# A graph layer and routed experts: tables from three and four groups, and expert tiles 0 and 1 in the last graph slots

**Profile.** How to read it: one execution, slowest core, us unless ns; L and a number is a source line. 1 busy time by engine, 2 the same in 40 slices (tenths; PEclk the granted TensorE clock), 3 DMA queues, 4 the chain that set the end, 5 groups by cost and what they waited for, 6 DMA issues and landing times.

```text
span 572.2 us, 16082 instructions
## 1 busy us (share of the span) xinstructions
PE 519.6 (91%) x4773; PEld 491.2 (86%) x4774; DVE 465.8 (81%) x1207; ACT 394.2 (69%) x912; POOL 321.7 (56%) x305
## 2 busy tenths in 40 slices
PE   1679879999999886999999999999999999999991
PEld 1559876877778886999999999999999999999991
DVE  5999997677778779788888888788887887888870
ACT  3999602665566455587887887887887877877861
POOL 6001010037777774788888697545956644655675
PEclk9999879999999979799999999999999999999996
DMA  3930028259974472576665565534654553544544
GB/s 68 270 126 2 2 61 283 83 165 311 311 250 168 139 252 84 113 161 132 127 115 96 98 107 85 92 69 64 109 85 74 89 86 67 89 74 79 98 51 52
DMA packets 58190, 68.50 MB, mean 120 GB/s; under 512 B 12963, under 2 KB 44909, under 8 KB 58014
## 3 DMA queue, kind: packets, MB, share of 16 engines
q0 software_dynamic: 20736, 27.13, 27.6%
q1 hardware_dynamic: 37406, 40.78, 25.7%
HBM read 31.52 MB, written 36.34 MB: 119 GB/s over the span
## 4 chain that ended last, share of the span: by engine, by line
PE 60%; DVE 14%; POOL 10%; issue 7%; DMA 5%; ACT 1%; POOLq 1%; DVEq 0%; ACTq 0%; SPq 0%
POOL routed L526 9%; PE bank L1287 9%; PE bank L1288 9%; PE bank L1289 9%; PE bank L1306 7%; PE bank L1307 7%; PE bank L1305 7%; DVE arena L755 6%; PE bank L1274 4%; PE bank L1241 3%; PE bank L1207 2%; DMA out_dram<-arena,y_row 2%; DVE arena L759 2%; DMA xg<-routed 1%; DMA arena<-in_dst_dram 1%
## 5 line engine op out<-in xcount | busy, mean ns | idle before, releaser
L553 POOL DMA_INDIRECT out_dram<-arena,y_row x104 | 180.7, 1738 | 30.8 <-issue 28.1
L668 ACT ACTIVATE hbuf<-bank,b1cur 128x256 f32<-128x256 f32 (+1 forms) x224 | 97.8, 463 | 70.9 <-PE bank L1289 70.9
L526 POOL DMA_INDIRECT routed<-arena,dest x98 | 103.1, 1053 | 75.2 <-DVE dest L893 45.6
L1287 PE MATMUL bank<-xth,w1cur 128*128 128x256 f32 (+1 forms) x448 | 128.8, 288 | 9.1 <-DVE xtl L1044 9.1
L1289 PE MATMUL bank<-xth,w1cur 128*128 128x256 f32 (+1 forms) x448 | 127.7, 285 | 0.0
L1288 PE MATMUL bank<-xtl,w1cur 128*128 128x256 f32 (+1 forms) x448 | 127.6, 285 | 0.0
L1305 PE MATMUL bank<-w2h,hth 128*128 x432 | 126.1, 292 | 0.2 <-DVE htl L1055 0.2
L1306 PE MATMUL bank<-w2l,hth 128*128 x432 | 121.5, 281 | 0.0
L1307 PE MATMUL bank<-w2h,htl 128*128 x432 | 121.5, 281 | 0.0
L1287 PEld LDWEIGHTS bank<-xth,w1cur 128*128 128x128 f32 x448 | 86.7, 194 | 11.2 <-DVE xtl L1044 5.4
L1289 PEld LDWEIGHTS bank<-xth,w1cur 128*128 128x128 f32 x448 | 86.9, 194 | 0.0
(11 more groups left out here) (217 smaller groups left out, 922.6 us busy)
## 6 DMA issues: line engine op xcount, KB each, us to landing
xg<-routed SPq DMA_DIRECT2D x52, 259.0 KB
arena<-in_x_dram SPq DMA_DIRECT2D x6, 896.0 KB, 7.6
w2l<-in_L_ffn_W_dram SPq DMA_DIRECT2D x1, 4096.0 KB, 18.3
w1r<-in_L_ffn_W_dram SPq DMA_DIRECT2D x8, 512.0 KB, 5.7
out_dram<-arena SPq DMA_DIRECT2D x7, 512.0 KB, 5.4
routed<-pad_rows SPq DMA_DIRECT2D x9, 259.0 KB, 3.9
out_dram<-arena SPq DMA_DIRECT2D x6, 384.0 KB
out_dram<-arena,y_row POOLq DMA_INDIRECT x108
```

The costliest lines, as they stand in the source:

```text
L526: pool.indirect_dma_start(out=routed[:, :], out_offset=bass.IndirectOffsetOnAxis(dest[0:rows, g % RINGS, k, j:j + 1], 0), in_=ring[g % RIN ...
L553: pool.indirect_dma_start(out=out[:, :], out_offset=bass.IndirectOffsetOnAxis(y_row[:, row, h:h + 1], 0), in_=ybuf[:, q, h, :], in_offset= ...
L668: act.activation(hbuf[:, b, m, 0:n], bank[2 + 2 * b + m // 2][:, (m % 2) * TILE:(m % 2) * TILE + n], ACT.Gelu, bias=b1cur[:, b, m:m + 1]). ...
L1287: pe.matmul(o, w1cur[:, b, 0, cols], xth[:, b, k, 0:n], start=(k == 0), stop=False)
```

**Old kernel.**

| | value |
|---|---|
| time, median of 3 runs | 574.06 us (572.42 to 578.04) |
| the profiled execution's own time | 574.09 us |
| its span | 572.2 us |
| mean granted TensorE clock | 0.971 |
| busy: PE / DVE / ACT / POOL | 519.6 / 465.8 / 394.2 / 321.7 us |
| share of the chain that ended last: PE / DVE / POOL / issue / DMA | 60 / 14 / 10 / 7 / 5 % |

**Computes.**

```python
deg = zeros(num_nodes).at[col].add(1.0)
feats = concatenate([f_deg, f_bet, f_clo, f_eig], axis=-1)    # each f = centrality * W + b
x = x + relu(feats @ W1 + b1) @ W2 + b2                       # x is 6250 x 256
xn = layernorm(x) * gamma + beta
top_vals, top_idx = top_k(xn @ Wr + br, 2)                    # 8 experts, 2 for a row
w = softmax(top_vals)
for e in range(8):
    h = gelu(xn @ W1[e] + b1[e])                              # 256 -> 512
    y = y + (h @ W2[e] + b2[e]) * w_full[..., e]              # 512 -> 256
out = x + y
```

**Change tried.** PLACE_SLOT is one slot earlier. The table of the first 20 tiles is made in two parts, of 12 tiles from three groups and of 8 from four, in slots 33 to 35 and 40 to 42. Tiles 0 and 1 are loaded ahead of the last group's stores, turned in slot 50, and their scaling, splits, weights and tile 0's first layer stand in the last graph slots. The late table's work (`late_counts`, `late_sums`, `late_rows`) stands behind tiles 7 and 10, where it stood around tiles 0 and 1. The output buffers and the late table lie over the feature buffers, the early table over `xg`. VectorE waits for the low weights' buffer by `h_ps` where it waited by `h_ready`.

```diff
-PLACE_SLOT = 19
+PLACE_SLOT = 18
...
+    FIRST_GROUPS = EARLY_GROUPS - 1
+    FIRST = (2 * FIRST_GROUPS * GROUP * P - E * (TILE - 1)) // TILE // 2 * 2
     EARLY = (2 * EARLY_GROUPS * GROUP * P - E * (TILE - 1)) // TILE // 2 * 2
...
-        at_cmp = at_gt
+        at_cmp = at_feat + 8 * D
         assert at_b2 + E * D <= 4 * RW and RINGS == 5
-        at_y = at_b2 + E * D
-        assert at_y + 8 * D <= 5 * RW
+        at_y = at_feat
...
+        table = xg[:, :, :, :].rearrange("p b h r -> p (b h r)")
+        early_a = table[:, 0:EARLY * E].rearrange("p (s e) -> p s e", e=E)
+        early_b = table[:, EARLY * E:2 * EARLY * E].rearrange("p (s e) -> p s e", e=E)
...
+                if g == GROUPS - 1:
+                    sp.wait_ge(S["early_table"], 1)
+                    for early_g in range(FIRST_GROUPS):
+                        sp.wait_ge(sent[early_g], 32 * GROUP)
+                    load_slot(0, 0)
+                    load_slot(1, 1)
...
-            sp.wait_ge(S["early_table"], 1)
-            for g in range(EARLY_GROUPS):
-                sp.wait_ge(sent[g], 32 * GROUP)
-            load_slot(0, 0)
-            load_slot(1, 1)
-
-            sp.dma_start(b2_bc, b2.rearrange("e d -> (e d)").rearrange("(a n) -> a n", a=1).to_broadcast([P, E * D])).then_inc(S["b2_in"], 16)
+            for s in (2, 3):
+                sp.wait_ge(S["weight_ready"], s - 1)
+                sp.wait_ge(S["xt_ps"], s - 1)
+                load_slot(s, s % 2)
+                if s == 2:
+                    sp.wait_ge(sent[FIRST_GROUPS], 32 * GROUP)
+                    sp.dma_start(b2_bc, b2.rearrange("e d -> (e d)").rearrange("(a n) -> a n", a=1).to_broadcast([P, E * D])).then_inc(S["b2_in"], 16)
             sp.wait_ge(S["fill_ready"], 1)
             for e in range(E):
-                s, b = e + 2, e % 2
-                sp.wait_ge(S["weight_ready"], s - 1)
-                sp.wait_ge(S["xt_ps"], s - 1)
-                load_slot(s, b)
+                s = e + 2
+                if e >= 2:
+                    sp.wait_ge(S["weight_ready"], s - 1)
+                    sp.wait_ge(S["xt_ps"], s - 1)
+                    load_slot(s, s % 2)
 
                 row = sp.value_load(pad_at[0:1, e:e + 1], min_val=0, max_val=SPARE_AT - TILE)
                 sp.dma_start(routed[bass.ds(row, TILE), :].rearrange("(p h) r -> p h r", h=2), pad_rows[:]).then_inc(S["pads_sent"], 16)
...
             for slot in range(LAST_SLOT):
+                if slot == TILES + 2:
+                    act.wait_ge(S["early_table"], 1)
+                    act.wait_ge(S["w1_in"], 16 * E)
+                    for s in range(2):
+                        e = act.value_load(slot_ei[0:1, s:s + 1], min_val=0, max_val=E - 1)
+                        high_weights(s, s, e)
+                    affine(0, 0)
+                if slot == TILES + 7:
+                    affine(1, 1)
+                    tanh(0, 0)
+                    tanh(1, 1)
...
-            act.wait_ge(S["early_table"], 1)
-            act.wait_ge(S["w1_in"], 16 * E)
-            for s in range(2):
-                e = act.value_load(slot_ei[0:1, s:s + 1], min_val=0, max_val=E - 1)
-                high_weights(s, s, e)
-            for s in range(2):
-                tanh(s, s)
-                affine(s, s)
...
             dve.tensor_scalar(valid[:], node_id[:, 0:1], float(TAIL), None, ALU.is_lt)
-            ROUTING = ((ROUTE_SLOT, route_first), (ROUTE_SLOT + 1, route_second), (ROUTE_SLOT + 2, route_mask),
-                       (PLACE_SLOT, route_places))
+            then(dve.memset(early[:], 0.0))
             for slot in range(1, LAST_SLOT + 1):
...
                 for g in range(GROUPS):
-                    for at, part in ROUTING:
-                        if slot == GROUP * g + at:
-                            part(g)
-                    if g == EARLY_GROUPS - 1 and slot == GROUP * g + PLACE_SLOT:
-                        dve.wait_ge(S["dest_ready"], EARLY_GROUPS)
-                        then(dve.tensor_copy(early_fill[:], fill[:]))
-                    if g == GROUPS - 2 and slot == GROUP * g + PLACE_SLOT:
-                        table_counts(early_fill)
+                    if slot == GROUP * g + ROUTE_SLOT:
+                        route_first(g)
+                    if slot == GROUP * g + ROUTE_SLOT + 1:
+                        route_second(g)
+                        route_mask(g)
+                    if slot == LAST_SLOT and g == 0:
+                        split_h(0, 0, 0)
+                        split_h(0, 0, 1)
+                    if slot == GROUP * g + PLACE_SLOT:
+                        route_places(g)
+                for groups, first, end in ((FIRST_GROUPS, 0, FIRST), (EARLY_GROUPS, FIRST, EARLY)):
+                    at = GROUP * (groups - 1) + PLACE_SLOT + 1
+                    if slot == at:
+                        dve.wait_ge(S["dest_ready"], groups)
+                        table_counts()
                         table_sums()
-                        table_rows(0, EARLY)
+                    if slot == at + 1:
+                        table_experts(first, end)
+                    if slot == at + 2:
+                        table_rows(first, end)
+                        if end == EARLY:
+                            dve.memset(early[:, E:E + 1], 0.0).then_inc(S["early_table"], 1)
+                if slot in (TILES + 2, TILES + 4):
+                    s = (slot - TILES - 2) // 2
+                    if s == 0:
+                        dve.wait_ge(S["w1_in"], 16 * E)
+                        dve.wait_ge(S["b1_in"], 16 * KH)
+                    e = dve.value_load(slot_ei[0:1, s:s + 1], min_val=0, max_val=E - 1)
+                    low_weights(s, s, e)
+                    leads(s, s, 16)
+                if slot == TILES + 3:
+                    split_x(0, 0)
+                if slot == TILES + 8:
+                    split_x(1, 1)
+                    softmax(0, 0, 0)
+                    softmax(1, 1, 1)
...
-            dve.wait_ge(S["w1_in"], 16 * E)
-            dve.wait_ge(S["b1_in"], 16 * KH)
-            dve.wait_ge(S["early_table"], 1)
-            e = dve.value_load(slot_ei[0:1, 0:1], min_val=0, max_val=E - 1)
-            low_weights(0, 0, e)
-            leads(0, 0, 16)
-            softmax(0, 0, 0)
-            split_x(0, 0)
-            leads(1, 1, 16)
-            e = dve.value_load(slot_ei[0:1, 1:2], min_val=0, max_val=E - 1)
-            low_weights(1, 1, e)
-            softmax(1, 1, 1)
-            split_x(1, 1)
             experts = {}
-            late_counts()
-            late_sums()
-            for q in (0, 1):
-                expert_step(q, q, 16 * ((q + 1) // 2 + 1), experts, 0)
-            late_rows()
             dve.wait_ge(S["b2_in"], 16)
-            dve.wait_ge(sent[4], 32 * GROUP)
-            for q in (2, 3):
+            for q in (1, 2, 3):
                 expert_step(q, q, 16 * ((q + 1) // 2 + 1), experts, 0)
             for i in range((EARLY - 4) // 8):
                 experts = {}
                 for q in range(8):
-                    expert_step(8 * i + 4 + q, q, 64 * i + 32 + 16 * ((q + 1) // 2 + 1), experts, 4 * i + 2)
+                    s = 8 * i + 4 + q
+                    expert_step(s, q, 64 * i + 32 + 16 * ((q + 1) // 2 + 1), experts, 4 * i + 2)
+                    if s == 7:
+                        late_counts()
+                        late_sums()
+                    if s == 10:
+                        late_rows()
...
+            pe.wait_ge(S["wrg_ready"], KD)
+            for slot in range(LAST_SLOT + 1):
+                if slot < TILES:
+                    hidden(slot)
+                if 1 <= slot <= TILES:
+                    gnn_out(slot - 1)
+                if slot == TILES + 1:
+                    pe.wait_ge(S["x1_ready"], TILES)
+                    turn_x(0, 0, 16)
+                    turn_x(1, 1, 16)
+                if TILES < slot < TILES + 9:
+                    keep_warm(20 if slot < TILES + 3 else 10)
+                if slot == TILES + 9:
+                    layer1(0, 0)
...
+            pe.wait_ge(S["w2_low"], E)
+            pe.wait_ge(S["logits_read"], GROUPS)
+            expert_step(1, 1, 32)
             pe.wait_ge(S["dest_ready"], GROUPS)
-            pe.wait_ge(S["w2_low"], E)
-            turn_x(0, 0, 16)
-            keep_warm(12)
-            turn_x(1, 1, 16)
-            keep_warm(60)
-            for q in range(4):
+            for q in (2, 3):
                 expert_step(q, q, 16 * ((q + 1) // 2 + 1))
```

More of the change, by code:

```diff
@@ L90, in gnn_ffn_kernel @@
     EARLY_GROUPS = GROUPS - 3
+    FIRST_GROUPS = EARLY_GROUPS - 1
+    FIRST = (2 * FIRST_GROUPS * GROUP * P - E * (TILE - 1)) // TILE // 2 * 2
     EARLY = (2 * EARLY_GROUPS * GROUP * P - E * (TILE - 1)) // TILE // 2 * 2
     assert SLOT_TILES - EARLY == 8 * SMALL + 4
-    assert SLOT_TILES % 8 == 0 and EARLY_GROUPS == RINGS - 1 and EARLY >= 4 + E
```

(175 more changed lines are left out.)

9 lines of the change are left out of this document (2 added, 7 removed).

**Forecast.** From about 230 us busy TensorE was taken to set the end, with GpSimd the other limit. Start 9 us plus xtl wait 7 us less late table 9 us gave 7 us gained: 567 us, 80% range 560 to 573.

**After the run.** The edit cost 2.6% of the run time.

The changed kernel took 590.97 us, the median of 4 runs (587.06 to 596.15), against 573.65 us for the kernel before (4 runs): a ratio of 1.0265, 95% interval 1.0156 to 1.0374. It is slower, by 1.6 to 3.7%. All ratios here are taken from fast runs alone, so the slow run of 596.15 us is in the median and not in the ratio. The profiled execution has a span of 585.8 us at a mean clock of 0.960, 13.6 us more than before.

The account below looks back on a forecast made before the run.

Parts of the forecast that it names:

- Tile 1's first layer at 202 to 203 us instead of 211.7: At the start of the expert tiles: follows the last graph slot, about 199 us, plus 3 to 4 us; 9 us gained.
- The 3 to 4 us: In the last graph slots: allowance for tile work and tables that VectorE and TensorE now carry there.
- The wait of 4.7 us for xtl: At the early expert tiles: late rows leave, ending TensorE's wait and about 2.3 us from slow clock; 7 us gained.
- The late table's work then costs 6 to 9 us: Behind tiles 7 and 10: TensorE waits about 2.6 and 3.8 us, with some slower clock; 6 to 9 us lost.
- GpSimd waits less and caps the gain at 9 us: At GpSimd's scatters: its 6.1 us wait for the first finished tile can go; four output buffers cap the gain.
- The sum: Over the whole kernel: 9 + 7 - 9 = 7 us gained.
- The rival that the prediction named: Last slots: tile work blocks in-order engines, start gains 2 us, later waits cost 10 us; 575 us, no separate chance given.

**Why the prediction was wrong.**

**The main cause.** The places (TensorE's counting of each row's position in its expert's region) were moved one slot earlier, and with them the mask that they read, which VectorE now makes in one slot with the second choice and behind it. TensorE reached the places before the mask was there, and waited 13.5 us in six of the seven groups (1.6 us before). VectorE waits for TensorE in these slots, so the waits go into the length of each group, and the clock fell after some of them. The kernel before with this one edit alone took 588.22 us against 575.28, 2.05% more; the changed kernel with only this undone took 578.5 us, 0.73% more than before instead of 2.65%. With VectorE's side of the edit alone (the mask in the slot of the second choice, the places where they were) the kernel took 573.89 against 574.81 us. The prediction had no term for this line of the diff.

**Tile 1's first layer at 202 to 203 us instead of 211.7, 9 us gained.** This is the step that failed. It assumed that the last slots still end near 199 us, with 3 to 4 us for the added work, and put the earlier places at nothing. Tile 1's first layer began at 221.7 us: 10 us lost. The last group's destinations (where its rows go, made from the places) came at 224.4 us instead of 198.7, and tile 2's turn, the transposition right behind tile 1's first layer, at 224.6 us instead of 214.6. The last tile's addition of x, ahead of all the added tile work, was already 14.3 us late, of which 10.5 us are the longer waits for the mask. From there to the last destinations it took 29.8 us instead of 18.4, with the clock at 0.50 from 205 to 220 us.

The 3 to 4 us were too little by themselves. With the places back, tile 1's first layer began at 209.2 us, a gain of 2.5 us and not of 9: the two tables stretched their groups from 14.2 to 17.8 and 17.2 us, 6.6 us together, and the last stretch, from the addition of x to the destinations, took 23.2 us instead of 18.4.

**The wait of 4.7 us for xtl (the low part of a tile's input) and the slow clock behind it go, 7 us gained.** Right: from tile 3's turn to tile 4's took 6.15 us instead of 13.4, so 7.3 us gained.

**The late table's work then costs 6 to 9 us behind tiles 7 and 10.** Right in mechanism and near in size. TensorE waited 2.5 and 4.1 us, where 2.6 and 3.8 were forecast (4.7 less 1 is 3.7), and with the slow clock behind them the stalls cost 4.2 and 5.8 us, 10.1 by tile 13. In the kernel before, with only this work moved, they were 4.4 and 7.2 us, against 10.5 us gained by tile 9, and the time did not change (ratio 0.9994). VectorE has little slack in a tile (16.7 of 20 us busy in the steady stretch before), so its table work stopped TensorE in both places that were tried, and each of these stops cost more than the wait.

**GpSimd waits less and caps the gain at 9 us.** The first half was wrong: the first output transfer came later, 235.7 us instead of 228.2, and GpSimd waited 14.3 us for it instead of 6.1. The cap did not set the end of the changed kernel. Output buffers can run out, though: with the places and the late table both put back, transfers began at 237.2 us and VectorE waited for output buffers around 320 us.

**The sum.** It was 9 + 7 - 9 = 7 us gained. Measured, in the same order: -10 + 7.3 - 10.1, 12.8 us lost, where the spans differ by 13.6 us. The rival that the prediction named, blocking in the last slots, had the right place for a part of the loss, but the larger part arose earlier, in every group from the first.

**Order on the engines, and the clock.** The Trainium skill, page "PSUM — Partial Sum Buffer", section "Engine vs sequencer instructions", states that the queues of ScalarE, VectorE and GpSimd are strict FIFO and that matmuls start in program order. The trace agrees: with the places early, TensorE stood 2.45 us at the places, and the next slot's matmul, which did not need the mask, came 0.34 us after them. The Trainium skill, page "TensorE: Matmul & The Clock Gate", part 1, section "What's actually happening", says of the clock that "the default state is throttled, and activity releases the throttle". The traces show both levels: 1.00 (2.4 GHz) in the steady stretch and 0.50 (1.2 GHz) after the stalls. They do not show that a busy engine is enough: the changed kernel's stretch from 205 to 220 us is busy throughout, at 0.50.

**What to carry to other kernels.**

In a software pipeline over in-order engines, a consumer moved a slot earlier is safe only if its producer is done a good part of a slot before. It does not help to move the producer along when it then stands behind other work in its slot, as the mask does here. Look in the timeline for how long the consumer waits today (0.40 us here said that there was no room), and multiply a new wait by the number of groups. Price every line of a diff, the constants too, in the stage where they repeat. Work moved off one visible stall comes back as another one where the engine that does it has no slack, and it can be late output transfers that pay for it.

**What the hardware showed unexpectedly.**

- TensorE's clock fell after some waits of 2.2 to 2.4 us in an otherwise full stage. In the changed kernel it was 0.66 in the 5 us after the second group's wait of 2.35 us, where four matmuls of a slot took 1.71 us from their start to the next instruction's, and 0.87 us in the slot after. It stayed at 1.00 after the waits of 2.17, 2.24, 2.68 and 2.68 us in the groups around it. In the kernel before with the places early it fell after four waits of 2.17 to 2.20 us and not after one of 2.45 us.
- Being busy does not tell the clock: in the last slots the trace has TensorE busy 5.00 of 5 us at 0.50 for three windows in a row. There it ran ten keep-busy matmuls a slot, turns and small products. The ten took 1.23 us, and 0.72 us in the kernel with the places back, whose clock was 1.00 there: a slow clock makes the slots longer.
- Two kernels with the same slots had 1.00 and 0.50 in the same stretch (200 to 215 us), 578.5 and 586.9 us in the whole. They ran on different chips and differ in the late table's place. What decided it is not known.
